# First-layer norms and channel mix as shared jobs inside relative attention

## What was changed

The three blocks after relative attention (norm, channel mix, norm) go. For each batch their work becomes seven further shared jobs in the pipeline of relative attention: "cent" and "var" (a norm), "gate", "relu" and "mixed" (channel mix), and "cent" and "var" again. For batches 0 to 6 they lie in the heads of the batch that follows; for the last batch they follow the last head, one after another, in seven steps.

The blend of a token with the one before is folded into weights: each mix matrix is scaled once by mu and once by 1 - mu, and two matmuls per product accumulate, the second on columns shifted by one. The sigmoid is computed as exp(-max(ln(1 + exp(-r)), -r)), the square of the relu on ScalarE, and the residual sum of the second norm as a second centring matmul. The scores now go straight to the exponentials' buffer, of which there are three, in place of a single buffer of their own. The weights of the second attention are loaded at its own start, no longer in the first norm's block.

```diff
+                weights.load(sp)
+FOLLOW = (("cent", 0, 5, 0), ("var", 0, 6, 0), ("gate", 0, 10, 0), ("relu", 0, 10, 2), ("mixed", 0, 13, 0), ("cent", 1, 14, 0),
+          ("var", 1, 14, 3))
+FOLLOW_LAST = (("cent", 0, 3, 0), ("var", 0, 4, 0), ("gate", 0, 5, 0), ("relu", 0, 5, 2), ("mixed", 0, 6, 0), ("cent", 1, 7, 0),
+               ("var", 1, 8, 0))
+    for b in range(B):
+        for kind, norm, r, part in FOLLOW if b + 1 < B else FOLLOW_LAST:
+            steps.setdefault((b + 1) * H + r, []).append((kind, b, norm, part))
+    for i in steps:
+        steps[i].sort(key=lambda job: job_part(i, job))
@@ relative_attention: tiles, loads @@
-        s = [sb(f"s{t}", [P, S]) for t in range(TB)]
-        lnd, rec = sb("lnd", [P, S]), sb("rec", [P, S])
+        rec = sb("rec", [P, S])
+        mr, mr_prev, mk, mk_prev, mv = (sb(n, [P, P]) for n in ("mr", "mr_prev", "mk", "mk_prev", "mv"))
+        mu, other_mu = sb("mu", [P, 2]), sb("other_mu", [P, 2])
+        cent, dev, gate, ksq = (sb(n, [P, S]) for n in ("cent", "dev", "gate", "ksq"))
+        due = lambda i, t, delay: [job for k in (i - 1, i) for job in steps.get(k, ()) if TB * k + job_part(k, job) + delay == TB * i + t]
+                *((dst[:], src) for dst, src in shared_consts), (mr[:], mix["W_r"]), (mk[:], mix["W_k"]), (mv[:], mix["W_v"]),
+                (mu[:, 0:1], mix["mu_r"]), (mu[:, 1:2], mix["mu_k"]))
@@ TensorE @@
+                    elif kind == "cent":
+                        done = nc.tensor.matmul(m_ps[:], m.center_w[:], m.xt[:, at(job[1])], start=True, stop=job[2] == 0)
+                        if job[2] == 1:
+                            done = nc.tensor.matmul(m_ps[:], m.center_w[:], gate[:], start=False, stop=True)
+                    elif kind == "var":
+                        pe.wait_ge(square_ready, 2 * job[1] + job[2] + 1)
+                        done = nc.tensor.matmul(m_ps[:], m.mean_w[:], dev[:], start=True, stop=True)
+                    elif kind in ("gate", "relu"):
+                        pe.wait_ge(normed_ready, 2 * job[1] + 1)
+                        if kind == "gate" and job[1] == 0:
+                            pe.wait_ge(mix_ready, 2)
+                        own, before = (mr, mr_prev) if kind == "gate" else (mk, mk_prev)
+                        nc.tensor.matmul(m_ps[:], own[:], m.xt[:, at(job[1])], start=True, stop=False)
+                        done = nc.tensor.matmul(m_ps[:, 1:S], before[:], m.xt[:, job[1] * S:(job[1] + 1) * S - 1], start=False, stop=True)
+                    elif kind == "mixed":
+                        pe.wait_ge(ksq_ready, job[1] + 1)
+                        done = nc.tensor.matmul(m_ps[:], mv[:], ksq[:], start=True, stop=True)
-                        if t == 0 or t == 2:
-                            for job in steps.get(i, ()):
-                                if job_part(i, job) == t:
-                                    shared(job)
-                                if i == first and t == 2 and job[0] == "q":
-                                    for j in range(1, GROUPS):
-                                        table(j)
+                        for job in steps.get(i, ()):
+                            if job_part(i, job) == t:
+                                shared(job)
+                            if i == first and t == 2 and job[0] == "q":
+                                for j in range(1, GROUPS):
+                                    table(j)
@@ ScalarE @@
-                        nc.scalar.activation(lnd[:], m_ps[:], ACT.Ln).then_inc(used, 1)
-                        act.wait_ge(used, n + 1)
                         if job[1] >= 1:
                             act.wait_ge(on_ready, job[1])
-                        nc.scalar.activation(rec[:], lnd[:], ACT.Exp, scale=-1.0).then_inc(rec_ready, 1)
+                        nc.scalar.activation(rec[:], m_ps[:], ACT.Ln).then_inc(used, 1)
+                        act.wait_ge(used, n + 1)
+                        nc.scalar.activation(rec[:], rec[:], ACT.Exp, scale=-1.0).then_inc(rec_ready, 1)
+                    elif kind == "var":
+                        nc.scalar.activation(dev[:], m_ps[:], ACT.Ln, bias=m.eps[:]).then_inc(used, 1)
+                        act.wait_ge(used, n + 1)
+                        nc.scalar.activation(dev[:], dev[:], ACT.Exp, scale=-0.5).then_inc(root_ready, 1)
+                    elif kind == "gate":
+                        nc.scalar.activation(gate[:], m_ps[:], ACT.Exp, scale=-1.0).then_inc(gate_ready, 1)
+                        nc.scalar.activation(cent[:], m_ps[:], ACT.Copy, scale=-1.0).then_inc(used, 1)
+                        act.wait_ge(gate_ready, 4 * job[1] + 1)
+                        nc.scalar.activation(gate[:], gate[:], ACT.Ln, bias=1.0).then_inc(gate_ready, 1)
+                    elif kind == "relu":
+                        nc.scalar.activation(ksq[:], m_ps[:], ACT.Relu).then_inc(used, 1)
+                        act.wait_ge(used, n + 1)
+                        nc.scalar.activation(ksq[:], ksq[:], ACT.Square).then_inc(ksq_ready, 1)
+
+                def square(job):
+                    n = 2 * job[1] + job[2]
+                    act.wait_ge(used, job_at[job] + 1)
+                    if n >= 1:
+                        act.wait_ge(normed_ready, n)
+                    nc.scalar.activation(dev[:], cent[:], ACT.Square).then_inc(square_ready, 1)
+
+                def gated(job):
+                    act.wait_ge(gate_ready, 4 * job[1] + 3)
+                    nc.scalar.activation(gate[:], gate[:], ACT.Exp, scale=-1.0).then_inc(gate_ready, 1)
 
                 def exps(g, t):
                     act.wait_ge(s_ready, TB * g + t + 1)
-                    if t == 0 and g >= EXS:
-                        act.wait_ge(t_ready, TB * (g - EXS + 1))
-                    nc.scalar.activation(ex[g % EXS][t][:], s[t][:], ACT.Exp, scale=-1.0, bias=ntop[:, g % 2, t:t + 1]).then_inc(ex_ready, 1)
+                    nc.scalar.activation(ex[g % EXS][t][:], ex[g % EXS][t][:], ACT.Exp, scale=-1.0, bias=ntop[:, g % 2, t:t + 1]).then_inc(ex_ready, 1)
...
+                        for job in due(i, t, 1):
+                            shared(job)
+                        for job in due(i, t, 2):
+                            if job[0] == "cent":
+                                square(job)
+                        for job in due(i, t, 3):
+                            if job[0] == "gate":
+                                gated(job)
@@ VectorE @@
-                    if g >= 1:
-                        dve.wait_ge(ex_ready, TB * (g - 1) + t + 1)
-                    nc.vector.tensor_tensor_reduce(s[t][:], ring[content_place(TB * g + t) % RING][:], rel[g % RINGS][:, t, :], 1.0, 3.0e38, ALU.add, ALU.min,
+                    if t == 0 and g >= EXS:
+                        dve.wait_ge(t_ready, TB * (g - EXS + 1))
+                    if g >= 2:
+                        dve.wait_ge(ex_ready, TB * (g - 2) + t + 1)
+                    nc.vector.tensor_tensor_reduce(ex[g % EXS][t][:], ring[content_place(TB * g + t) % RING][:], rel[g % RINGS][:, t, :], 1.0, 3.0e38, ALU.add, ALU.min,
...
+                    elif kind == "cent":
+                        dve.wait_ge(made, n + 1)
+                        nc.vector.tensor_copy(cent[:], m_ps[:]).then_inc(used, 1)
+                    elif kind == "mixed":
+                        dve.wait_ge(made, n + 1)
+                        dve.wait_ge(gate_ready, 4 * job[1] + 4)
+                        nc.vector.tensor_tensor(gate[:], m_ps[:], gate[:], ALU.mult).then_inc(used, 1)
+
+                def softened(job):
+                    dve.wait_ge(used, job_at[job] + 1)
+                    dve.wait_ge(gate_ready, 4 * job[1] + 2)
+                    nc.vector.tensor_tensor(gate[:], gate[:], cent[:], ALU.max).then_inc(gate_ready, 1)
+
+                def scaled(job):
+                    n = 2 * job[1] + job[2]
+                    dve.wait_ge(root_ready, n + 1)
+                    nc.vector.tensor_tensor(m.xt[:, at(job[1])], cent[:], dev[:], ALU.mult).then_inc(normed_ready, 1)
...
+                        nc.vector.tensor_scalar(other_mu[:], mu[:], -1.0, 1.0, ALU.mult, ALU.add).then_inc(mu_ready, 1)
+                        dve.wait_ge(mu_ready, 1)
+                        for k, (own, before) in enumerate(((mr, mr_prev), (mk, mk_prev))):
+                            nc.vector.tensor_scalar(before[:], own[:], other_mu[:, k:k + 1], None, ALU.mult).then_inc(prev_ready, 1)
+                            dve.wait_ge(prev_ready, k + 1)
+                            nc.vector.tensor_scalar(own[:], own[:], mu[:, k:k + 1], None, ALU.mult).then_inc(mix_ready, 1)
...
+                        for job in due(i, t, 1):
+                            if job[0] in ("cent", "mixed"):
+                                shared(job)
+                        for job in due(i, t, 2):
+                            if job[0] == "var":
+                                scaled(job)
```

(43 more changed lines are left out.)

## What the kernel has to compute

```python
def _L0_attn_ref(x, Wq, bq, Wk, bk, Wv, bv, Wp, bp, Wo, bo, u, v):
    ...
    content_score = jnp.einsum('bhsp,bhtp->bhst', q + u, k)
    pos_score = _relative_shift(jnp.einsum('bhsp,htp->bhst', q + v, pos))
    score = (content_score + pos_score) / jnp.sqrt(jnp.float32(P))
    out = jnp.einsum('bhst,bhtp->bhsp', jax.nn.softmax(score, axis=-1), val)
    return out.transpose(0, 2, 1, 3).reshape(B, S, D) @ Wo + bo

def _L0_ffn_ref(x, W_r, W_k, W_v, mu_r, mu_k):
    x_prev = jnp.concatenate([jnp.zeros((B, 1, C), x.dtype), x[:, :-1, :]], axis=1)
    xr = mu_r * x + (1.0 - mu_r) * x_prev
    xk = mu_k * x + (1.0 - mu_k) * x_prev
    r = jax.nn.sigmoid(jnp.einsum('btc,dc->btd', xr, W_r))
    k_act = jnp.square(jax.nn.relu(jnp.einsum('btc,dc->btd', xk, W_k)))
    return r * jnp.einsum('btc,dc->btd', k_act, W_v)

x = L0_attn_x                                    # 8 batches of 512 tokens, 128 channels, 16 heads of 8
x = _layernorm(x + _L0_attn_ref(x, ...))
x = _layernorm(x + _L0_ffn_ref(x, ...))
x = _layernorm(x + _L1_attn_ref(x, ...))         # softmax over the batch
...
```

## The kernel as it stood

| what | value |
|---|---|
| time, median of three | 2686.03 us |
| span of the profiled execution (slowest of 8 cores) | 2695.1 us |
| spans of all cores | 2648.1 to 2695.1 us |
| PE busy | 2167.6 us (80%) |
| DVE busy | 1907.7 us (71%) |
| ACT busy | 1742.1 us (65%) |
| POOL busy | 1298.1 us (48%) |
| DMA | 352.29 MB, mean 131 GB/s |

### One profiled run, no edit

One profiled execution on the slowest core, in us unless ns is written; L12 is line 12 of the kernel. 1 busy time (PEld: TensorE's weight loads), 2 busy tenths in 40 slices (PEclk: granted clock), 3 DMA queues, 4 the chain that ended last, 5 costly groups with the idle time before them and its releaser, 6 DMA issues. The chain is left out here.

```text
span 2695.1 us, 49981 instructions; the slowest of 8 cores (2648.1 to 2695.1 us)
## 1 busy us (share of the span) xinstructions
PE 2167.6 (80%) x17330; PEld 1270.4 (47%) x17330; DVE 1907.7 (71%) x3191; ACT 1742.1 (65%) x3536; POOL 1298.1 (48%) x849
## 2 busy tenths in 40 slices
PE   5889889888888887777777776887888888897856
PEld 2444444444444433444444444565555546464533
DVE  4777767777776765799999999226675758576642
ACT  4888777877787756567676766335565657475612
POOL 5555445445544304588888888103241524233220
PEclk8999999999998998899999999798998989899966
DMA  6999999999999940202020100402232222223200
GB/s 198 310 311 304 293 292 292 307 287 287 289 289 284 304 138 1 48 2 41 2 41 2 17 9 2 131 1 62 63 75 62 72 71 63 74 51 86 60 1 4
DMA packets 197142, 352.29 MB, mean 131 GB/s; under 512 B 25462, under 2 KB 43772, under 8 KB 195132
## 3 DMA queue, kind: packets, MB, share of 16 engines
q1 hardware_dynamic: 196172, 348.44, 44.4%
q10 hardware_dynamic: 720, 0.66, 0.1%
HBM read 161.84 MB, written 142.87 MB: 113 GB/s over the span
## 5 line engine op out<-in xcount | busy, mean ns | idle before, releaser
L666 POOL TENSOR_TENSOR l1a_prob<-l1a_ex,l1a_rec 128x1024 f32<-128x1024 f32 x256 | 515.3, 2013 | 85.7 <-ACT l1a_rec L623 85.7
L1093 DVE CUSTOM_DVE_ANT_0 l0a_s<-l0a_ring_psum,l0a_rel 128x512 f32<-128x512 f32 x512 | 351.1, 687 | 254.0 <-PE l0a_ring_psum L954 163.8
L1060 ACT ACTIVATE l0a_pc<-l0a_pps_psum 128x640 f32<-128x640 f32 x512 | 355.8, 696 | 107.9 <-PE l0a_pps_psum L943 106.2
L1053 ACT ACTIVATE l0a_ex<-l0a_s,l0a_ntop 128x512 f32<-128x512 f32 x512 | 367.5, 718 | 74.8 <-DVE l0a_ntop L1093 67.0
L961 PE MATMUL l0a_ring_psum<-model_ident,l0a_ex 128*128 128x128 f32 x2048 | 323.6, 282 | 87.7 <-DVE l0a_ntop L1093 85.6
L615 ACT ACTIVATE l1a_ex<-l1a_s_psum 128x1024 f32<-128x1024 f32 x256 | 262.6, 1026 | 178.3 <-PE l1a_s_psum L530 178.0
L1100 DVE COPY l0a_et<-l0a_ring_psum 128x512 f32<-128x512 f32 x512 | 351.9, 688 | 11.1 <-PE l0a_ring_psum L961 8.5
L961 PEld LDWEIGHTS l0a_ring_psum<-model_ident,l0a_ex 128*128 128x128 f32 x2048 | 237.3, 144 | 167.6 <-DVE l0a_ntop L1093 108.8
L580 DVE TENSOR_REDUCE l1a_top<-l1a_s_psum 128x128 bf16<-128x1024 f32 x256 | 310.0, 1211 | 8.1 <-PE l1a_s_psum L523 8.1
L587 DVE TENSOR_REDUCE l1a_total<-l1a_ex 128x128 f32<-128x1024 f32 x256 | 308.7, 1206 | 2.2 <-ACT l1a_ex L615 2.2
L864 POOL TENSOR_SCALAR l0a_own_k<-l0a_kk,l0a_marks 128x512 f16<-128x512 f16 x128 | 199.7, 1566 | 222.4 <-PE l0a_ring_psum L954 222.3
(11 more groups left out here) (343 smaller groups left out, 4162.0 us busy)
## 6 DMA issues: line engine op xcount, KB each, us to landing
scratch<-l0a_pc SPq DMA_DIRECT2D x512, 272.0 KB, 6.3
l0a_rel<-scratch SPq DMA_DIRECT2D x128, 1024.0 KB, 9.4
l2fa_swappedk<-l2fa_rawk SPq DMA_DIRECT2D x192, 64.0 KB, 2.0
l2fa_swappedq<-l2fa_rawq SPq DMA_DIRECT2D x192, 64.0 KB, 2.0
l2f_wqkv<-in_L_ffn_Wqkv SPq DMA_DIRECT2D x6, 1536.0 KB, 6.7
l2f_vev<-l2fa_v SPq DMA_DIRECT2D x48, 128.0 KB, 2.3
l1fw_w<-in_L_ffn_w SPq DMA_DIRECT2D x16, 256.0 KB, 5.4
l2f_wo<-in_L_ffn_Wo SPq DMA_DIRECT2D x6, 512.0 KB, 8.0
```

Source lines behind the costliest of these rows:

```text
L666: nc.gpsimd.tensor_tensor(prob[n % PROBS][:].rearrange("p b q -> p q b"), ex[n % EXS][:], rec[n % EXS][:].rearrange("p (q b) -> p q b", b= ...
L1053: nc.scalar.activation(ex[g % EXS][t][:], s[t][:], ACT.Exp, scale=-1.0, bias=ntop[:, g % 2, t:t + 1]).then_inc(ex_ready, 1)
L1060: nc.scalar.activation(pc[g % KEPT][:, t, :], p_ps[t % 2][:, first_col:first_col + WIN], ACT.Copy).then_inc(pc_ready, 1)
L1093: nc.vector.tensor_tensor_reduce(s[t][:], ring[content_place(TB * g + t) % RING][:], rel[g % RINGS][:, t, :], 1.0, 3.0e38, ALU.add, ALU.mi ...
```

## A guess before measuring

The prediction took the DMA round trip of the position scores to bound relative attention, with TensorE next. From 2686 us, 41 us saved between the attentions and 17 us added inside attention gave 2662 us, range 2634 to 2690 us.

## Timing with the edit

The kernel now needs 1.0% less time.

The changed kernel takes 2665.3 us at the median of five runs (2654.69 to 2748.84); its ratio to the kernel before is 0.9899, with a 95% interval of 0.9868 to 0.9929. On the 2686.03 us of before that is 2658.9 us, 27 us less. (Two of the five runs had one die at a clock of 0.87 to 0.90; the ratio leaves them out.) The profiled execution has a span of 2652.9 us.

What follows compares the result with a forecast made beforehand.

Steps and rivals of the forecast that it cites:

- What bounds attention: Relative attention: the DMA round trip of position scores holds a 113 us stretch; TensorE is next, 15.4 us short of it.
- What goes: Between the last job of relative attention and the second attention: a 70.4 us stretch goes, all of it on the path.
- What comes back at the boundary: Last batch's seven jobs alone: norms 15 us, channel mix 11, barrier 1, weights 2.5; some 29 us remain, 41 us saved.
- What the jobs cost inside attention: Relative attention: ten matmuls, some 10 us of TensorE per batch; 2 to 3 us per batch show, 17 us over seven.
- the wait for transfers: VectorE's scores in relative attention: 30 us waited in 56 heads, 8.6 us per batch, takes up most of the new work.
- The strongest way to the other side: Relative attention: TensorE stalls on the jobs' ten matmuls, 9 us per batch, 63 us in all, 2708 us; slower had 0.12.

## Review

### Why the prediction was right, and what it did not see

The main cause of the outcome: the blocks between the two attentions shrank from 70.4 us to 27.5 us on the path of every core, and the seven batches of jobs that moved into attention, which cost TensorE 10.3 us each, were paid for on the slowest core by what waits for DMA had cost it before: its batch went from 118.5 to 117.6 us in spite of them, while that of the fastest went from 112.0 to 117.9 us. Without those waits the change loses: with half of the position-score writes left out on both sides it took 2643 us against 2613 us.

- **What bounds attention.** The forecast said the DMA round trip, with TensorE next, 15.4 us short of a 113 us stretch. Right for the kernel before: with half of the writes left out, a batch of 16 heads fell from 112 to 118.5 us, by core, to 106.8 to 107.2 us on all (the DMA engines are at nine tenths from the second to the fourteenth slice of that kernel's page, and at six tenths in the first). It did not say that the change would turn this around. After it TensorE is busy 426.8 of 470.2 us, and dropping half of the writes shortens a batch by only 0.3 us; only the start of attention, by 10 us, and its last batch, by 3 us, still gain from it.
- **What goes.** The forecast was 70.4 us, read from the timeline of the slowest core, and all of it on the path. Right: from the read of the last projection to the second attention it was 71.1 to 72.3 us on the eight cores, and 25.4 to 28.3 us after the change.
- **What comes back at the boundary.** The forecast was 29 us: two norms 15, the channel mix 11, a barrier 1, weights 2.5. Measured: norms 5.9 us (995.30 to 1001.22) and 8.4 us (1013.33 to 1021.78), the mix 12.1 us (1001.22 to 1013.33), the barrier 1.0 us, and 3.5 us until the weights had landed: 31 us. The sum held, in part by luck: the mix, taken as five matmuls of 1.02 us and seven passes of 0.65 us, adds up to 9.7 us and not 11, and the 2.5 us for the weights was an estimate with no row behind it. One price was off, because TensorE's clock was at its lower level in the lone chain (see the last section): a pair of accumulating matmuls took 3.8 us, from 1001.37 to 1005.15, not 2 times 1.02.
- **What the jobs cost inside attention.** The forecast was 10 us of TensorE per batch, of which 2 to 3 us would show, 17 us in all. The first number is what the engines pay, 10.3 us with the transfers out of the way, but it is 8.7 us of TensorE busy and 1.6 us idle, where ten matmuls at 1.02 us gave 10.2 us. The second came out on what sets the time: 43 us less at the boundary, 3.5 us more for the weights, and 27 us gained leave 12 us for seven batches, under 2 us each. The step that failed is the one under it, that the wait for transfers, read on one core, would take up most of the work. Most of it was taken up only on the two slowest cores, which went from 118.5 to 117.6 and from 116.7 to 118.1 us per batch. Even on the slowest one half of the room was not a wait: over four batches its TensorE busy time rose from 412.56 us at a granted clock of 0.96 to 426.96 us at 1.00. That is 3.6 us per batch for jobs whose own busy time is 8.7 us, so 5.1 us came back on TensorE as its clock rose, a term that the forecast did not have. Elsewhere the jobs showed more: the two fastest went from 112.1 and 112.0 to 117.4 and 117.9 us, about half of the jobs' price, and the median core gave back 34 us. The median span was 2650.6 us before and 2648.9 us after: for a typical core the change is nearly neutral, and the metric gained because it is the slowest core's.
- **The strongest way to the other side** was 9 us per batch, 63 us in all, and 2708 us. Its price was close, 72 us with transfers out of the way; what kept it from coming true is that the cores that set the time had up to 11.7 us per batch to win back (118.5 less 106.8), 5.3 us of it TensorE busy (412.56 less 391.34 us over four batches) and the rest idle.
- **The looser buffers for the scores** were given no gain, and put in alone they gave a ratio of 0.9994 to the kernel before (0.9952 to 1.0036).

How the waits were made on the kernel before shows in its two extreme cores, each over four batches:

```profile
core 0: us, PE busy (x) PEld busy (x) DVE busy (x) ACT busy (x) POOL busy (x), PEclk, DMA share, GB/s
406.06:855.65 449.59, 400.99 (x2471) 214.24 (x2471) 344.68 (x794) 374.68 (x609) 229.60 (x160) 0.99 0.98 309
...
core 2: us, PE busy (x) PEld busy (x) DVE busy (x) ACT busy (x) POOL busy (x), PEclk, DMA share, GB/s
426.33:903.62 477.29, 412.56 (x2471) 220.12 (x2471) 345.36 (x793) 375.13 (x609) 229.59 (x160) 0.96 0.96 291
```

Both do the same 2471 matmul records with DMA engines near full, but one moves 309 GB/s and the other 291. The slow core also pays on TensorE: its granted clock is 0.96 in a stretch with 64.7 us of TensorE idle, and the same work takes 412.6 us in place of 401.0 us at 0.99 with 48.6 us idle. With half of the writes and the jobs left out it takes 391.3 us, at 1.00 with 36.4 us idle.

The slow cores came in twos: cores 2 and 3 in this profile (118.5 and 116.7 us per batch), cores 0 and 1 in a profile of the kernel with only the buffers changed (116.6 and 115.8 us, the other six at 112.1 to 115.2 us). The Trainium skill, in the HBM Reference (Specifications), states that the two NeuronCores of a memory domain share its bandwidth. The pairs in these two profiles agree with that. Their rates do not add up to one fixed sum, though (309 GB/s on core 0 against 291 on core 2, with partners of like speed), and no run here isolates a pair, so why one pair is slower stays open.

### What to carry to other kernels

Before moving work into a stage that waits for transfers, look at every core, not only the slowest: the room that will hide the work may be large on two cores of eight (11.7 and 9.9 us per batch here, for jobs of 10.3 us) and smaller on the others (5.2 to 7.5 us), which then get slower. Find the engines' own floor by cutting the traffic and nothing else (here 106.8 us against 112 to 118.5); the room for new work is the distance to it, and it is spent once: after this change a further job should cost its full time (no run here tries one), and a cut in the traffic gains 0.3 us per batch until TensorE has less to do. When two changes compete for one slack, try them in both orders: leaving out half of the writes takes the time from 2686 to 2613 us before this change and from 2659 to 2643 us after it, across sessions in which the kernel before itself differed by 12 us (2686 and 2674).

### What was not expected of the hardware

The spread of the cores. With the same program and the same bytes, one core walked a batch in 112.0 us and another in 118.5 us, at DMA shares of 0.98 and 0.96; with a quarter less traffic they take 106.8 to 107.2 us, and 106.9 us on all eight where the jobs are left out of the changed kernel.

The clock in a lone chain. In the tail after the last head the granted clock goes up and down within a few microseconds:

```profile
core 4: us, PE busy (x) PEld busy (x) DVE busy (x) ACT busy (x) POOL busy (x), PEclk, DMA share, GB/s
...
1001.00:1005.30 4.30, 3.75 (x4) 1.17 (x4) 0.22 (x1) 0.15 (x1) 0.00 (x0) 0.50 0.00 0
1006.00:1010.20 4.20, 3.78 (x4) 1.17 (x4) 0.69 (x1) 0.85 (x3) 0.00 (x0) 0.53 0.00 0
1011.00:1013.00 2.00, 1.10 (x2) 0.30 (x2) 0.36 (x1) 0.88 (x2) 0.00 (x0) 1.00 0.00 0
1013.00:1017.20 4.20, 3.65 (x4) 1.18 (x4) 0.46 (x2) 0.00 (x0) 0.00 (x0) 0.59 0.00 0
```

At 0.50, the lower level of 1.2 GHz, a pair of matmuls takes 3.8 us; at 1.00 a single one takes 1.1 us. The idle time just before does not sort them: TensorE had stood idle for 2.25, 1.17 and 0.78 us before the three pairs and 1.44 us before the single one at 1011.5. The Trainium skill, in TensorE: Matmul & The Clock Gate (Part 1, the HAM clock gate), says that the gate knows just two levels and follows how busy the engine has lately been. On the levels the rows agree, as 0.50 and 1.00 are the ends and 0.53 and 0.59 can be mixtures of them. The three pairs cost the chain about 5 us (three times 3.8 less 2.2).
